# Spreading a bias over the partitions: a two-part split on GpSimd, or plain float32 one-row products in the warm-up

## What was changed

The split of the bias (`biases_high` on ScalarE, `biases_low` on POOL) is gone, with its four buffers. `biases_spread` on TensorE, behind the modulation columns, makes three plain float32 products of one row of ones with the bias row: one into the bank that ScalarE copies to `kvb_rows`, two into the banks of tiles 0 and 1, whose key/value products then add to them. ScalarE copies `kvb_rows` and loads the exponential's table before it modulates the first group. The warm products write to bank 5 in place of 7.

```diff
--- before.py
+++ after.py
@@ -207,9 +207,7 @@
         silu_rep = sb("silu_rep", [P, DC, P], stack=prep)
 
         brow = sb("brow", [2, 2 * D], stack=prep)
-        ones, onesR = sb("ones", [2, P], stack=prep), sb("onesR", [2, P], F32R, prep)
-        kvbH, kvb_rest = sb("kvbH", [2, 2 * D], F32R, prep), sb("kvb_rest", [2, 2 * D], stack=prep)
-        kvb_parts = sb("kvb_parts", [2, 2 * D], F32R, prep)
+        ones = sb("ones", [2, P], stack=prep)
         kvb_rows = sb("kvb_rows", [P, 2 * D], stack=prep)
         ga_row = sb("ga_row", [P, D], stack=prep)
         gains = sb("gains", [P, DC], stack=prep)
@@ -255,7 +253,7 @@
         in_gu = [sem("in_gate"), sem("in_up")]
         in_mod = [sem(f"in_mod{j}") for j in range(2)]
         names = """consts zeroed silu_ready bqk_ready onecol_ready mod_full mod_ready kvb_ready
-            kvbH_ready kvb_step kvb_parts_ready kvb_full kvb_rows_ready bias_in gain_full gain_copied gain_step gain_ready rows_full rows_ready gabo_step gabo_ready
+            kvb_full kvb_rows_ready bias_in gain_full gain_copied gain_step gain_ready rows_full rows_ready gabo_step gabo_ready
             wo_ready absmax_ready scale_ready nsc_ready rcp_ready v_ready a_ready s_ready q_ready wq_ready
             weights_full weightsH_ready guL_ready wdL_ready wd_padded""".split()
         W = {n: sem("w_" + n) for n in names}
@@ -375,16 +373,6 @@
                 pool.wait_ge(in_bias, 16)
                 nc.gpsimd.tensor_scalar(brow[:, 0:D], brow[:, 0:D], 1.0, None, ALU.add).then_inc(W["kvb_ready"], 1)
 
-            def biases_low():
-                pool.wait_ge(W["kvbH_ready"], 1)
-                pool.wait_ge(W["consts"], 7)
-                nc.gpsimd.tensor_tensor(kvb_rest[:], brow[:], kvbH[:], ALU.subtract).then_inc(W["kvb_step"], 1)
-                pool.wait_ge(W["kvb_step"], 1)
-                nc.gpsimd.tensor_scalar(brow[:], kvbH[:], ident[0:2, 0:1], None, ALU.mult).then_inc(W["kvb_step"], 1)
-                nc.gpsimd.tensor_scalar(kvb_rest[:], kvb_rest[:], ident[0:2, 1:2], None, ALU.mult).then_inc(W["kvb_step"], 1)
-                pool.wait_ge(W["kvb_step"], 3)
-                nc.gpsimd.tensor_tensor(kvb_parts[:], kvb_rest[:], brow[:], ALU.add).then_inc(W["kvb_parts_ready"], 1)
-
             def front_rstd(g):
                 pool.wait_ge(S["ve_ready"], g + 1)
                 nc.gpsimd.tensor_tensor(rstd[:, g], var_eps[:, g], mhalf[:], ALU.pow).then_inc(S["rstd_ready"], 1)
@@ -514,7 +502,6 @@
             constants()
             biases_one()
             front_rstd(0)
-            biases_low()
             front_rstd(1)
             for s in range(-1, LAST_SLOT):
                 for job in WEIGHT_JOBS_IN.get(s - 1, []):
@@ -557,12 +544,6 @@
                 nc.scalar.activation(siluT[:], cT, ACT.Silu).then_inc(W["silu_ready"], 1)
                 nc.scalar.activation(silu_rep[:], cT.unsqueeze(2).broadcast_to([P, DC, P]), ACT.Silu).then_inc(W["silu_ready"], 1)
 
-            def biases_high():
-                act.wait_ge(W["kvb_ready"], 1)
-                act.wait_ge(W["consts"], 5)
-                nc.scalar.activation(kvbH[:], brow[:], ACT.Copy)
-                nc.scalar.activation(onesR[:], ones[:], ACT.Copy).then_inc(W["kvbH_ready"], 1)
-
             def exponential_ahead():
                 act.wait_ge(W["consts"], 5)
                 nc.scalar.activation(early[:], minus_one[:], ACT.Exp)
@@ -729,8 +710,6 @@
                 g, jobs = front_jobs(s)
                 jobs = sum(jobs, [])
                 if BIAS_FROM <= s + 1 < PAST:
-                    if s + 1 == BIAS_FROM:
-                        bias_rows()
                     bias_in(s + 1)
                 if s < PAST:
                     past_values(s)
@@ -796,9 +775,9 @@
 
             loads()
             condition()
-            biases_high()
+            bias_rows()
+            exponential_ahead()
             modulate(0, 0)
-            exponential_ahead()
             for s in range(-1, LAST_SLOT):
                 if s < TILES - 1:
                     for job in WEIGHT_JOBS_IN.get(s - 1, []):
@@ -897,17 +876,17 @@
                     pe.wait_ge(S["hT_ready"], 2 * g + 2)
                 for kc in range(DC):
                     last = nc.tensor.matmul(b, hT[:, g % 2, kc, tok], wqkv[:, kc, D:3 * D],
-                                            start=(kc == 0 and t < BIAS_FROM), stop=(kc == DC - 1 and t >= BIAS_FROM),
-                                            skip_group_check=True)
-                if t == 0:
-                    pe.wait_ge(W["kvb_parts_ready"], 1)
-                if t < BIAS_FROM:
-                    last = nc.tensor.matmul(b, onesR[:], kvb_parts[:], start=False, stop=True, skip_group_check=True)
+                                            start=False, stop=(kc == DC - 1), skip_group_check=True)
                 last.then_inc(S["kvproj_ready"], 1)
-                if t == 0:
-
-                    b = take(BANK[("bias",)], (W["kvb_rows_ready"], 1))
-                    nc.tensor.matmul(b, onesR[:], kvb_parts[:], start=True, stop=True).then_inc(W["kvb_full"], 1)
+
+            def biases_spread():
+
+                pe.wait_ge(W["kvb_ready"], 1)
+                b = take(BANK[("bias",)], (W["kvb_rows_ready"], 1))
+                nc.tensor.matmul(b, ones[0:1, :], brow[0:1, :], start=True, stop=True).then_inc(W["kvb_full"], 1)
+                for t in range(BIAS_FROM):
+                    nc.tensor.matmul(banks[:, BANK[("kv", t)], :], ones[0:1, :], brow[0:1, :], start=True, stop=False,
+                                     skip_group_check=True)
 
             def front(g, job):
                 bank, o = BANK[("front", g, job)], g - PAST // GT
@@ -1178,7 +1157,7 @@
             pe.wait_ge(W["consts"], 7)
             def keep_warm(n):
                 for _ in range(n):
-                    nc.tensor.matmul(banks[:, 7, 0:P], ident[:], causal[:], start=True, stop=True)
+                    nc.tensor.matmul(banks[:, 5, 0:P], ident[:], causal[:], start=True, stop=True)
 
             keep_warm(WARM_UP)
             for job in JOBS[-1]:
@@ -1186,6 +1165,8 @@
                     front(0, job[2])
                 elif job[0] == "mod":
                     start_job(job)
+                if job[0] == "mod":
+                    biases_spread()
                 keep_warm(KEEP_WARM.get(job[-1], 0))
             for s in range(0, TILES):
                 attention(s)
```

## The program it belongs to

```python
mod = (_silu(c) @ wmod).reshape(4, 6, 1, -1)
sa, ca, ga, sb, cb, gb = (mod[:, i] for i in range(6))
h = _layernorm(x) * (1 + ca) + sa
q = phi(h @ Wq.T + bq)            # phi(z) = elu(z) + 1, 16 heads of 16
k = phi(h @ Wk.T + bk)
v = h @ Wv.T + bv
numer = q . cumsum(k v^T);  denom = q . cumsum(k)
x = x + ga * ((numer / (denom + 1e-6)) @ Wo.T + bo)
h = _layernorm(x) * (1 + cb) + sb
gate, up = fp4_linear(h, w_gate), fp4_linear(h, w_up)
x = x + gb * fp4_linear(silu(gate) * up, w_down)
```

## Where the time went without the edit

| | |
|---|---|
| median of 3 runs | 194.41 us (193.03 to 195.28) |
| the profiled execution: time, span of its slowest core | 192.49 us, 190.8 us |
| spans of the 8 cores | 188.4 to 190.8 us |
| PE busy | 168.6 us, 88% |
| VectorE (DVE) busy | 141.3 us, 74% |
| GpSimd (POOL) busy | 110.8 us, 58% |
| ScalarE (ACT) busy | 100.9 us, 53% |
| chain that ended last, by engine | PE 34%, DVE 31%, issue 12%, ACT 12%, POOL 8% |

### One profiled run, no edit

One profiled execution on the slowest core, in us unless ns is written; L12 is line 12 of the kernel. 1 busy time (PEld: TensorE's weight loads), 2 busy tenths in 40 slices (PEclk: granted clock), 3 DMA queues, 4 the chain that ended last, 5 costly groups with the idle time before them and its releaser, 6 DMA issues.

```text
span 190.8 us, 3433 instructions; the slowest of 8 cores (188.4 to 190.8 us)
## 1 busy us (share of the span) xinstructions
PE 168.6 (88%) x1197; PEld 130.4 (68%) x1197; DVE 141.3 (74%) x327; ACT 100.9 (53%) x197; POOL 110.8 (58%) x140
## 2 busy tenths in 40 slices
PE   2999889999969998999998989988755999999894
PEld 2973454644657864587886878867545997898894
DVE  2469898872797691674974988689989689976983
ACT  3116979879966765372736481760244245335330
POOL 5298464599257848015168669476767766543630
PEclk9999999999996999999999999999995699999999
DMA  4999970000000000000000000000000000000012
GB/s 100 243 276 342 299 235 11 2 0 2 0 3 0 0 3 0 0 3 0 2 5 0 3 0 3 0 0 0 0 0 2 27 3 27 27 5 27 0 47 66
DMA packets 6677, 8.43 MB, mean 44 GB/s; under 512 B 514, under 2 KB 5506, under 8 KB 6660
## 3 DMA queue, kind: packets, MB, share of 16 engines
q1 hardware_dynamic: 6512, 8.19, 14.3%
q10 hardware_dynamic: 148, 0.01, 0.1%
HBM read 7.16 MB, written 1.05 MB: 43 GB/s over the span
## 4 chain that ended last, share of the span: by engine, by line
PE 34%; DVE 31%; issue 12%; ACT 12%; POOL 8%; DMA 2%; ACTq 0%; DVEq 0%; POOLq 0%
PE banks L1143 7%; PE banks L930 4%; PE banks L1092 4%; PE banks L957 3%; DVE f_h L1464 3%; DVE f_hmax L1471 3%; PE banks L1025 3%; ACT ex L654 2%; DMA brow<-kv_bias 2%; PE banks L1005 2%; DVE f_xa L1434 2%; DVE f_hsc L1476 2%; ACT ex L659 2%; POOL f_xq L473 2%; POOL rstd L390 2%
## 5 line engine op out<-in xcount | busy, mean ns | idle before, releaser
L1092 PE MATMUL banks<-guH,f_xqTH 128*128 128x512 f32 (+1 forms) x48 | 19.1, 397 | 1.3 <-DVE f_ha L1457 1.3
L446 POOL TENSOR_SCALAR_AFFINE_SELECT sT<-sT 128x1024 f32<-128x1024 f32 x8 | 8.8, 1098 | 17.9 <-ACT sT L746 17.8
L494 POOL TENSOR_TENSOR f_hv<-f_h,f_hr 128x704 f32<-128x704 f32 (+2 forms) x10 | 12.5, 1246 | 10.8 <-DVE f_hr L1479 10.8
L1092 PE MATMUL banks<-guH,f_xqTL 128*128 128x512 f32 (+1 forms) x48 | 18.0, 375 | 0.0
L1092 PE MATMUL banks<-guL,f_xqTH 128*128 128x512 f32 (+1 forms) x48 | 17.9, 373 | 0.0
L486 POOL TENSOR_TENSOR f_ha<-f_ha,f_hnsc 128x704 f32<-128x704 f32 (+2 forms) x10 | 11.5, 1152 | 9.6 <-DVE f_ha L1457 9.3
L899 PE MATMUL banks<-wqkv,hT 128*128 128x512 f32 x32 | 15.6, 609 | 1.2 <-ACT banks L636 0.9
L930 PE MATMUL banks<-hT,wqkv 128*128 128x512 f32 x32 | 15.1, 605 | 1.0 <-DVE phiT L1313 0.9
L1313 DVE SCALAR_TENSOR_TENSOR phiT<-banks,bqk,ex 128x512 f32<-128x512 f32 x8 | 6.0, 750 | 11.6 <-ACT ex L659 11.6
L717 ACT ACTIVATE banks<-f_hv 128x704 f32<-128x704 f32 (+2 forms) x10 | 6.4, 645 | 14.9 <-POOL f_hv L494 14.9
L1143 PE MATMUL banks<-wdH,hqTH 128*128 128x256 f32 x48 | 13.6, 308 | 0.7 <-DVE X L1447 0.7
(11 more groups left out here) (172 smaller groups left out, 498.3 us busy)
## 6 DMA issues: line engine op xcount, KB each, us to landing
phiT<-x_first SPq DMA_DIRECT2D x2, 512.0 KB, 8.4
X<-x_own SPq DMA_DIRECT2D x2, 512.0 KB, 11.3
wmod_sb<-wmod SPq DMA_DIRECT2D x1, 1024.0 KB, 13.2
out<-X SPq DMA_DIRECT2D x8, 128.0 KB, 1.7
raw_d<-w_down SPq DMA_DIRECT2D x1, 704.0 KB, 11.9
raw_gu<-w_gate SPq DMA_DIRECT2D x1, 640.0 KB, 11.5
raw_gu<-w_up SPq DMA_DIRECT2D x1, 640.0 KB, 11.0
wmod_sb<-wmod SPq DMA_DIRECT2D x1, 512.0 KB, 7.8
```

Of the source, the lines that this page charges most:

```text
L446: nc.gpsimd.affine_select(out=b, in_=b, compare_op=ALU.is_ge, fill=0.0, base=0, pattern=[[0, HPC], [1, P]], channel_multiplier=-1).then_in ...
L494: nc.gpsimd.tensor_tensor(blocks(hv[:, T % 2, lo:hi]), blocks(h[:, T % 2, lo:hi]), per_block(hr[:, T % 4, lo // BLK:hi // BLK], (hi - lo) ...
L1092: last = nc.tensor.matmul(banks[:, base + piece, 0:w], x[:, T // 2 % 2, kc, p, :], g[:, kc, lo:lo + w], start=(n == 0), stop=(n == len(pro ...
```

## Expected

The first 17 us were read as one TensorE chain without room: three products add 2.9 us, tile 0 ends 1.4 later, and without ScalarE's copy 0.9 to 1.0 us remains at tile 2, giving 195.4 us (193.3 to 197.2).

## Timing with the edit

Run time went up by 7.9%.

The changed kernel takes 209.11 us (median of 4, 208.34 to 209.95), the kernel before 193.72 us (median of 4). The ratio is 1.0792, with a 95% interval of 1.064 to 1.0943: slower by 15 us, where 1 us was forecast. The ratio counts only the two executions in which both halves of the chip were slowed alike; the medians differ by the same 15.4 us. In the four executions of the changed kernel four, six, eight and four cores ran at a mean granted clock of 0.82 to 0.84; the other cores, and every core of the profiled execution of the kernel before, were above 0.95. (The granted clock is the share of TensorE's full clock that the chip let through.)

What follows compares the result with a forecast made beforehand.

Steps and rivals of the forecast that it cites:

- The price of the three one-row products: TensorE behind the modulation columns: three plain float32 products of 512 columns add an estimated 2.9 us, from 1.95 us for two.
- The delay: TensorE before tile 2: last transpose near 15.7 instead of 13.78, 0.9 to 1.0 us left at tile 2, no slack later.
- 1.4 us: First tile's key/value products on TensorE: they start 1.9 us later but end only 1.4 us later.
- the copy's 0.58: ScalarE's copy of the spread rows, 0.58 us, moves ahead into an idle stretch and leaves the later queue.
- The split's wait: POOL's split ended at 16.31, tile 0's products at 16.73, so waiting for the split cost almost nothing.
- a product of 0.5 us that leaves the chain: TensorE behind tile 0: removing the one-row product takes 0.50 us out of the chain.
- The other side: Start of the kernel: idle POOL shortens VectorE's small operations, products of tiles 0 and 1 close up; then 193.4 us.

## Afterwards

### Why the prediction was wrong

**The main cause.** The forecast was 195.4 us, and the changed kernel took 209.1. From about 25 to about 185 us a granted clock of 0.81 held on two to eight cores in most executions, and that is 11 of the 15 us: in one execution a core at 0.81 needed 180.9 us from the start of tile 2 to its end, and a core at full clock 168.1. The change did two things to TensorE ahead of it, and what either does to the clock was not forecast. Its one-row products let the granted clock fall to 0.5 for three to seven microseconds on every core of the profiled execution, and the removal of the bias products closed the products of tiles 0 and 1 up into one stretch of eight records. With five small warm products put back between and behind those of tiles 0 and 1 the changed kernel took 197.1 us and no core went to 0.81; without them it took 208.3 us on the same chip. With 128 rows in place of one, zeros in the others, the clock did not fall, and it took 194.3 us.

**The price of the three one-row products, put at 2.9 us, and of the eight transposes behind them, put at 1.04 us.** Both were taken at full clock. The products took 2.8 us with 128 rows, and with one row where the clock fell only behind them; on a core whose clock fell under them they took 4.3 us, and the transposes 1.92. That the clock stays the same under any product that keeps TensorE busy was taken for granted, and is the step that failed first. The trace counts TensorE as busy for all 5.00 us of the window from 14 to 19 us, at a clock of 0.50; busy time is no sign that the clock will stay. The Trainium skill, page "TensorE: Matmul & The Clock Gate", Part 1, sets the clock by how busy the PE has lately been. The busy time that this trace counts did not decide it: the rows of the products made the difference, with the engine in records all the time.

**The delay: last transpose 1.9 us late, tile 2 by 0.9 to 1.0 us, nothing won back behind it.** As a mechanism this was right, with the size too low (its own terms, 1.4 us less the copy's 0.58, leave 0.8). With 128 rows, and so without the fall, the last transpose ended at 15.8 us against 13.8 before, tile 2 started 1.3 us later, and the kernel lost 1.7 us (194.34 against 192.63). With the fall on top, tile 2 started 4.5 us later on the slowest core, and the one execution of the changed kernel without any core at 0.81, among six on one chip, took 197.29 us, 4.5 above the kernel before there. So the fall is worth an estimated 2.8 us of it.

**The split's wait at almost nothing, and a product of 0.5 us that leaves the chain.** Right as a price, since the split was done at 16.3 us and the products at 16.7, and wrong as an account. The bias products also stood between and behind the products of tiles 0 and 1. Taking them out made the stretch unbroken, and in none of 37 executions with something between those products did a core go to 0.81, in 12 of 18 without. This is the second step that failed, because it looked at their own time only.

**A term left out: the 170 us from tile 2 to the end, taken to stay as they are.** The sum needs this, and no reason was given. The kernel before took 169.5 us for them, a core of the changed kernel at full clock 168.1, and one at 0.81 took 180.9; on that one TensorE has 77% of the chain, against 34% before. An estimated account of the 15.4 us, put together from runs on different chips, is then 1.7 for the delay (from the run with 128 rows), 2.8 for the fall, and 11.0 for the 0.81 (208.26, the median of the six, less 197.29).

**The other side**, that an idle POOL would let VectorE's small operations run shorter, the first tiles close up, and the delay be more than won back. Its first half came: VectorE's four normalisations ahead of the transposes took 1.38 us in place of 2.61, in every run without the split, and 2.61 again in the run that kept the split and added one-row products. The eight records of tiles 0 and 1 took 3.67 us, where they spanned 4.5 before. But the tokens were then ready at 9.5 us, and the transposes stood behind the one-row products until 17.1; VectorE waited 6.9 us for them. Even with 128 rows, and so without the fall, the kernel was 1.7 us slower than before.

**What stays open.** Neither condition decides an execution. The unbroken stretch without the fall went with the 0.81 in one of four executions, stretch and fall in 11 of 14, the fall without the stretch in none of 12. What in the stretch counts is not shown: where it was unbroken, TensorE also waited longer ahead of tile 2 (1.3 to 1.6 us, against 1.0 or less where it was broken, with one core of the kernel before as the exception: 1.5 us and no 0.81), and the 0.81 began 0.3 to 1.4 us behind the start of that wait. Why some pairs of cores are hit and not others, no run shows.

### What to carry to other kernels

Products of one row kept TensorE in the records here but not its clock, in the changed kernel and when added to the kernel before. If a small operand is to be spread ahead of the real work, try all 128 rows, with zeros in the others, and look at the granted clock of the stretch behind it. When all eight cores run the same program, read the clock of every core before anything else, as a pair of cores at 0.81 sets the time of all. And when a small product is taken out from between large ones, its own time is not all that leaves: the large ones come together.

### What the hardware showed beyond that

A granted clock of 0.81 was held for 160 us, but for one fall to 0.50 of 3.4 to 6.8 us near 160 us, in the products as in the row: four records of a tile took 2.36 us against 1.95. It came in whole pairs of cores (0 and 1, 2 and 3, 4 and 5, 6 and 7): one, two, three or four pairs of an execution, never one core alone. The two cores of a pair also share a batch entry, but which pairs were hit changed between executions of one kernel. The Trainium skill, page "TensorE: Matmul & The Clock Gate", Part 1, tells of a peak-current limiter that takes a whole die to 13/16 (0.8125) of the clock once three of its cores run dense matmuls. The value agrees. The extent does not: in seven of the twelve executions with 0.81 only two cores of eight were taken down. Nor did three cores suffice here: all eight ran nearly the same products in 21 executions of the kernel before, with none at 0.81.
